# Graph attention in four-stage steps: the scaled accumulator joins the sum on TensorE, ScalarE writes the sum back, and the operations of a step stand in another order

### Which function is being tuned?

```python
def _L0_gnn_ref(inputs, conv_weights, attn_l, attn_r, h_bias, edge_src, edge_dst, edge_type):
    feat_all = jnp.einsum('ni,rhid->rnhd', inputs, conv_weights)
    feat_src_e = feat_all[edge_type, edge_src]
    feat_dst_e = feat_all[edge_type, edge_dst]
    el = jnp.sum(feat_src_e * attn_l[edge_type], axis=-1)
    er = jnp.sum(feat_dst_e * attn_r[edge_type], axis=-1)
    e = jax.nn.leaky_relu(el + er, negative_slope=LEAKY_SLOPE)
    m = jax.ops.segment_max(e, edge_dst, num_segments=N_NODES)
    ex = jnp.exp(e - m[edge_dst])
    denom = jax.ops.segment_sum(ex, edge_dst, num_segments=N_NODES)
    alpha = ex / denom[edge_dst]
    h = jax.ops.segment_sum(alpha[..., None] * feat_src_e, edge_dst, num_segments=N_NODES)
    return h.reshape(N_NODES, OUT_FEAT) + h_bias
```

### Which lines change?

TensorE adds `shrunk` itself: a matmul with the fp32 identity as weights adds it into `psum` as the last of the group's sum. ScalarE copies `psum` to `acc`, where VectorE added. The rest of the diff is order. The table names the work of each engine in a step by stage (the number is the stage).

| engine | before | after |
|---|---|---|
| VectorE | 1 ert, 0 onehot, 1 ers, 4 add to acc, 3 f, 1 z, 2 tmax, 1 e, 2 mparts high, mnew, mparts low, drop, 1 e low, 2 below | 1 ert, ers, z, 0 onehot, 1 e, 3 f, 2 tmax, 1 e low, 2 mnew, mparts high, drop, mparts low, below |
| ScalarE | 3 ex, 1 codes, 3 f column, products k=2, 3 keep, 0 onehotT, 3 products k=3, 1 e high, 3 shrunk, 1 eT | 3 ex, f column, products k=2, 4 copy to acc, 1 codes, 0 onehotT, 1 e high, 3 products k=3, shrunk, 2 keep, 1 eT |
| TensorE | 0 pT, 3 sums k=0,1, 0 terms, 3 sums k=2,3, 2 pme, 1 pE, 1 pmax | 0 pT, 3 sums k=0,1,2, 0 terms, 3 sums k=3, 1 pE, 2 pme, 3 add shrunk, 1 pmax |

```diff
@@ VectorE
-                if 4 in parts:
-                    bin4 = bin_of(dve, g4)
...
-                if 4 in parts:
-                    dve.wait_ge(sum_ready, g4 + 1)
-                    dve.wait_ge(shrunk_ready, (g4 + 1) * HEADS)
-                    v.tensor_tensor(flat(flat(acc[:, bass.ds(bin4, 1), :, :], "p a b c -> p a (b c)")), flat(shrunk[:, :, :]), psum[:, 0:HEADS * H1], ALU.add).then_inc(acc_done, 1)
@@ ScalarE
+                if 4 in parts:
+                    bin4 = bin_of(act, t - 4)
                 if 3 in parts:
...
+                    products(ON_DVE)
+                if 4 in parts:
+                    g = t - 4
+                    act.wait_ge(sum_ready, g + 1)
+                    nc.scalar.activation(flat(flat(acc[:, bass.ds(bin4, 1), :, :], "p a b c -> p a (b c)")), psum[:, 0:HEADS * H1], ACT.Copy).then_inc(acc_done, 1)
...
                 if 3 in parts:
                     g = t - 3
+                    for k in range(ON_DVE + 1, K):
+                        products(k)
                     wait_positive(act, acc_done, g)
                     act.wait_ge(keep_ready, g + 1)
+                    wait_positive(act, sum_ready, g)
                     for h in range(HEADS):
                         nc.scalar.activation(shrunk[:, h, :], flat(acc[:, bass.ds(bin3, 1), h, :]), ACT.Copy,
                                              scale=keep[s3][:, h:h + 1]).then_inc(shrunk_ready, 1)
+                if 2 in parts:
+                    g = t - 2
+                    act.wait_ge(drop_ready, g + 1)
+                    wait_positive(act, shrunk_ready, (g - 3) * HEADS)
+                    nc.scalar.activation(keep[s2][:, :], drop[:, :], ACT.Exp).then_inc(keep_ready, 1)
@@ TensorE
-                        ins = nc.tensor.matmul(psum[:, 0:HEADS * H1], oh[s3][:, k, :], flat(f[(u - 3) % 2][:, k, :, :]), start=(k == 0), stop=(k == K - 1))
-                    return ins
+                        ins = nc.tensor.matmul(psum[:, 0:HEADS * H1], oh[s3][:, k, :], flat(f[(u - 3) % 2][:, k, :, :]), start=(k == 0), stop=False)
...
-                    sums(g, range(ON_DVE))
+                    sums(g, range(ON_DVE + 1))
...
-                    sums(t - 3, range(ON_DVE, K)).then_inc(sum_ready, 1)
+                    sums(t - 3, range(ON_DVE + 1, K))
...
+                if 3 in parts:
+                    pe.wait_ge(shrunk_ready, (t - 2) * HEADS)
+                    nc.tensor.matmul(psum[:, 0:HEADS * H1], c["ident"][:, :], flat(shrunk[:, :, :]), start=False, stop=True).then_inc(sum_ready, 1)
```

More of the change, by code:

```diff
@@ L1100, in step @@
                                     typ[:, bass.ds(g1 * K, K), :].unsqueeze(2).broadcast_to([P, K, HEADS, RELS]), ALU.mult).then_inc(picked, 1)
+                if 1 in parts:
+                    dve.wait_ge(picked, g1 + 1)
+                    v.tensor_reduce(ers[:, :, :], ert[:, :, :, :], AX.X, ALU.add).then_inc(ers_ready, 1)
+                if 1 in parts:
+                    dve.wait_ge(got_s[s1], ((i + 1) if u else i) * 16 * K)
+                    dve.wait_ge(ers_ready, g1 + 1)
+                    v.tensor_tensor(z[:, :, :], ers[:, :, :], got[s1][:, :, D:FW], ALU.add).then_inc(z_ready, 1)
                 if 0 in parts:
@@ L1106, in step @@
                                     dest.unsqueeze(2).broadcast_to([P, K, P]), ALU.is_equal).then_inc(oh_ready, 1)
-                if 4 in parts:
-                    bin4 = bin_of(dve, g4)
                 if 1 in parts:
-                    dve.wait_ge(picked, g1 + 1)
-                    v.tensor_reduce(ers[:, :, :], ert[:, :, :, :], AX.X, ALU.add).then_inc(ers_ready, 1)
-                if 4 in parts:
-                    dve.wait_ge(sum_ready, g4 + 1)
-                    dve.wait_ge(shrunk_ready, (g4 + 1) * HEADS)
-                    v.tensor_tensor(flat(flat(acc[:, bass.ds(bin4, 1), :, :], "p a b c -> p a (b c)")), flat(shrunk[:, :, :]), psum[:, 0:HEADS * H1], ALU.add).then_inc(acc_done, 1)
+                    dve.wait_ge(z_ready, g1 + 1)
+                    v.scalar_tensor_tensor(out=e[s1][:, :, :], in0=z[:, :, :], scalar=SLOPE, in1=z[:, :, :], op0=ALU.mult, op1=ALU.max).then_inc(e_done, 1)
                 if 3 in parts:
@@ L1121, in step @@
                                     ex[:, 0:n, :].unsqueeze(3).broadcast_to([P, n, HEADS, HD]), ALU.mult).then_inc(f_ready, 1)
[L1122 to L1125, removed]
                 if 2 in parts:
@@ L1129, in step @@
                 if 1 in parts:
-                    dve.wait_ge(z_ready, g1 + 1)
-                    v.scalar_tensor_tensor(out=e[s1][:, :, :], in0=z[:, :, :], scalar=SLOPE, in1=z[:, :, :], op0=ALU.mult, op1=ALU.max).then_inc(e_done, 1)
+                    dve.wait_ge(high, g1 + 1)
+                    v.tensor_tensor(at[1], e[s1][:, :, :], at[0], ALU.subtract).then_inc(e_ready, 1)
                 if 2 in parts:
@@ L1134, in step @@
                     wait_positive(dve, me_ready, g2)
+                    running_maximum(mnew[s2][:, :], mnew_ready)
                     running_maximum(mparts[:, 0, :], m_high)
-                    running_maximum(mnew[s2][:, :], mnew_ready)
-                    dve.wait_ge(m_high, g2 + 1)
                     dve.wait_ge(mnew_ready, g2 + 1)
-                    v.tensor_tensor(mparts[:, 1, :], mnew[s2][:, :], mparts[:, 0, :], ALU.subtract).then_inc(m_ready, 1)
                     wait_positive(dve, keep_ready, g2)
@@ L1142, in step @@
                                            op0=ALU.add, op1=ALU.subtract).then_inc(drop_ready, 1)
-                if 1 in parts:
-                    dve.wait_ge(high, g1 + 1)
-                    v.tensor_tensor(at[1], e[s1][:, :, :], at[0], ALU.subtract).then_inc(e_ready, 1)
+                    dve.wait_ge(m_high, g2 + 1)
+                    v.tensor_tensor(mparts[:, 1, :], mnew[s2][:, :], mparts[:, 0, :], ALU.subtract).then_inc(m_ready, 1)
                 if 2 in parts:
@@ L1188, in products @@
                                              scale=ex[:, k, h:h + 1]).then_inc(last_ready, 1)
+                if 4 in parts:
+                    bin4 = bin_of(act, t - 4)
                 if 3 in parts:
                     g = t - 3
-                    bin3 = bin_of(act, g)
                     act.wait_ge(below_ready, g + 1)
@@ L1196, in step @@
                     nc.scalar.activation(ex[:, :, :], below[:, :, :], ACT.Exp).then_inc(ex_ready, 1)
+                    wait_positive(act, sum_ready, g - 1)
+                    nc.scalar.activation(f[(u - 3) % 2][:, :, :, HD], below[:, :, :], ACT.Exp).then_inc(col_ready, 1)
+                    act.wait_ge(ex_ready, g + 1)
+                    act.wait_ge(got_s[s3], ((i + 1) if u == 3 else i) * 16 * K)
+                    products(ON_DVE)
[3 more added lines that the diff above has]
+                    nc.scalar.activation(flat(flat(acc[:, bass.ds(bin4, 1), :, :], "p a b c -> p a (b c)")), psum[:, 0:HEADS * H1], ACT.Copy).then_inc(acc_done, 1)
                 if 1 in parts:
@@ L1201, in step @@
                                          ACT.Copy).then_inc(codes_ready, 1)
[L1202 to L1213, removed]
                 if 0 in parts:
@@ L1218, in step @@
                 if 3 in parts:
-                    for k in range(ON_DVE + 1, K):
-                        products(k)
+                    bin3 = bin_of(act, t - 3)
                 if 1 in parts:
@@ L1269, in step @@
                     ins.then_inc(turned, 1)
+                if 0 in parts:
+                    bin0 = bin_of(pe, t)
                 if 3 in parts:
@@ L1274, in step @@
                     pe.wait_ge(f_ready, g + 1)
-                    sums(g, range(ON_DVE))
-                if 0 in parts:
-                    bin0 = bin_of(pe, t)
+                    sums(g, range(ON_DVE + 1))
                 if 0 in parts:
@@ L1286, in step @@
                 if 3 in parts:
-                    sums(t - 3, range(ON_DVE, K)).then_inc(sum_ready, 1)
+                    sums(t - 3, range(ON_DVE + 1, K))
+                if 1 in parts:
+                    g = t - 1
+                    pe.wait_ge(e_ready, g + 1)
+                    pe.wait_ge(codes_ready, g + 1)
+                    wait_positive(pe, eT_ready, g)
+                    for h in range(HEADS):
+                        ins = nc.tensor.transpose(pE[:, h * P:(h + 1) * P], spread[s1][:, h, :], c["identb"][:, :])
+                    ins.then_inc(spread_turned, 1)
                 if 2 in parts:
```

### What did one profiled run look like?

How to read it: one execution, slowest core, us unless ns; L and a number is a source line. 1 busy time by engine, 2 the same in 40 slices (tenths; PEclk the granted TensorE clock), 3 DMA queues, 4 the chain that set the end, 5 groups by cost and what they waited for, 6 DMA issues and landing times. The chain is left out here.

```text
span 3387.7 us, 66486 instructions
## 1 busy us (share of the span) xinstructions
PE 2739.1 (81%) x16490; PEld 2048.5 (60%) x16491; DVE 2135.6 (63%) x5107; ACT 1480.4 (44%) x4487; POOL 2004.6 (59%) x1967
## 2 busy tenths in 40 slices
PE   5499993777777777772699599999999884899996
PEld 1288641445445455451555388888888754798886
DVE  8633573888888888885344588888888745211110
ACT  1222493677777777772233333333333231122221
POOL 3677687577777777767577566666666400244442
PEclk8699996699999999986599699999999985999998
DMA  4444301233333333382000433232332403465654
GB/s 126 138 139 135 98 9 29 71 83 86 87 86 86 86 86 85 83 79 37 9 10 10 145 91 87 85 87 87 87 86 86 70 1 111 121 156 154 160 148 112
DMA packets 199302, 299.19 MB, mean 88 GB/s; under 512 B 55564, under 2 KB 144821, under 8 KB 198518
## 3 DMA queue, kind: packets, MB, share of 16 engines
q0 software_dynamic: 89024, 169.58, 23.1%
q1 hardware_dynamic: 110198, 128.71, 11.8%
HBM read 231.14 MB, written 70.79 MB: 89 GB/s over the span
## 5 line engine op out<-in xcount | busy, mean ns | idle before, releaser
L1024 POOL DMA_INDIRECT att_got<-feat,att_recs x588 | 579.4, 985 | 249.9 <-issue 171.8
L1630 POOL DMA_INDIRECT conv_got<-xtab,conv_rowidx x500 | 484.5, 969 | 276.3 <-DVE conv_msg L1745 158.4
L304 POOL DMA_INDIRECT table<-recs_rec,recs_addr x375 | 402.3, 1073 | 166.1 <-issue 115.8
L1261 PE MATMUL att_psum<-att_f,att_onehot 128*128 128x260 f32 x1176 | 392.4, 464 | 79.4 <-DVE att_f L1120 79.4
L1685 PE MATMUL conv_pf<-conv_wf,conv_act 128*128 128x256 f32 x2000 | 453.3, 379 | 0.0
L1685 PEld LDWEIGHTS conv_pf<-conv_wf,conv_act 128*128 128x128 f32 x2000 | 380.1, 190 | 64.8 <-issue 0.3
L1651 ACT ACTIVATE conv_act<-conv_p,conv_bf 128x512 f32<-128x512 f32 x250 | 158.3, 684 | 496.6 <-PE conv_p L1677 496.5
L1128 DVE TENSOR_REDUCE att_tmax<-att_pmax 128x4 f32<-128x2048 f32 x147 | 335.7, 2283 | 1.8 <-PE att_pmax L1309 1.8
L304 POOL DMA_INDIRECT table<-l0a_rec,l0a_addr x237 | 239.8, 1012 | 135.5 <-issue 75.3
L1261 PEld LDWEIGHTS att_psum<-att_f,att_onehot 128*128 128x128 f32 x1176 | 236.7, 223 | 128.6 <-issue 59.5
L2139 PE MATMUL moe_p<-moe_xT,rt_w 128*128 128x128 f32 x2368 | 289.1, 281 | 26.0 <-DMA rt_w<-in_L_ffn_w 15.8
(11 more groups left out here) (399 smaller groups left out, 4990.1 us busy)
## 6 DMA issues: line engine op xcount, KB each, us to landing
rt_w<-in_L_ffn_w SPq DMA_DIRECT2D x96, 512.0 KB, 4.1
feat<-l0a_feat_out SPq DMA_DIRECT2D x30, 1040.0 KB
att_got<-feat,att_recs POOLq DMA_INDIRECT x588
conv_got<-xtab,conv_rowidx POOLq DMA_INDIRECT x500
xtab<-ln_row SPq DMA_DIRECT2D x60, 128.0 KB, 1.7
table<-recs_rec,recs_addr POOLq DMA_INDIRECT x469, 2.1
table<-l0a_empty SPq DMA_DIRECT2D x50, 120.0 KB
conv_recs<-table SPq DMA_DIRECT2D x1, 5568.0 KB
```

Source lines behind the costliest of these rows:

```text
L304: self.nc.gpsimd.indirect_dma_start(out=self.table, out_offset=bass.IndirectOffsetOnAxis(ap=self.addrs[:, j:j + 1], axis=0), in_=self.recs ...
L1024: nc.gpsimd.indirect_dma_start(out=got[u][:, k, :], out_offset=None, in_=feat, in_offset=bass.IndirectOffsetOnAxis(ap=words[:, (g * K + k ...
L1261: ins = nc.tensor.matmul(psum[:, 0:HEADS * H1], oh[s3][:, k, :], flat(f[(u - 3) % 2][:, k, :, :]), start=(k == 0), stop=(k == K - 1))
L1630: nc.gpsimd.indirect_dma_start(out=got[g % 3][:, k, :], out_offset=None, in_=xtab, in_offset=bass.IndirectOffsetOnAxis(ap=rowidx[:, g * K ...
```

### How long did it take before?

| | before |
|---|---|
| time, median of 3 runs | 3389.21 us |
| time of the profiled execution itself | 3389.43 us |
| its span in the profile | 3387.7 us |
| mean granted TensorE clock | 0.898 of full speed |
| TensorE matmul, busy over the span | 2739.1 us (81%) |
| VectorE | 2135.6 us (63%) |
| ScalarE | 1480.4 us (44%) |
| GpSimd | 2004.6 us (59%) |

### What did the forecast say?

VectorE's chain was taken to bound the attention stage; 0.43 us less about 0.25 saves 0.18 us a step, over 147 steps 26 us, so 3389 becomes 3363 us, 8 times in 10 between 3328 and 3400 us.

### Faster or slower?

The kernel now needs 0.72% more time.

The changed kernel took 3411.29 us (median of 9 runs, 3403.52 to 3418.1) against 3387.78 us for the kernel before (median of 10 runs). The ratio is 1.0072, with a 95% interval of 1.0059 to 1.0085: it is slower by 24 us. The span of its profiled execution is 3412.9 us.

The account below looks back on a forecast made before the run.

Parts of the forecast that it names:

- VectorE's chain sets the step: Attention stage: VectorE, busy 88.6% of 1000 to 1100 us, sets the 6.3 us step through one chain of operations.
- 0.43 us saved by the addition: VectorE in the attention stage: the change takes the addition, 0.43 us a step, from its chain.
- 0.25 us given back by the new order: VectorE: back-to-back ert, ers, z cost 0.1 to 0.2 us, `below` waits for pme behind pE; about 0.25 us taken.
- ScalarE and TensorE would fit into the step: Attention stage: ScalarE rises from 5.0 to 5.4 us, TensorE from 4.8 to 5.4; both fit into 6 us, little slack.
- GpSimd limits the gain: GpSimd in the attention stage: of 970 us it waits only 63 us for products, 0.47 us a step, limiting the gain.
- The strongest way to the other side, 3415 us: TensorE's sums wait for ScalarE's copy, pme ends 0.2 us late, step 6.5 us; slower by over 0.2% had chance 0.23.

### Why was the prediction wrong?

The change was forecast at 3363 us, faster by 26 us, and the kernel took 3411 us, slower by 24 us, outside the range of 3328 to 3400 us. The main cause is where z and e were put on VectorE: with the same accumulator on TensorE and ScalarE, and only z and e moved from in front of the one-hot matrix and the products to behind them, the kernel took 3362.79 us, ratio 0.9939 to the kernel before (the changed kernel's is 1.0072). The second cause is on TensorE, where pE was put ahead of pme: with pme in front again and nothing else changed the kernel took 3398.75 us, ratio 1.0039. Both put back together were not run.

The names: ert and ers pick and add up the destination's score of each edge, z adds the source's score from the gathered row, e is z behind the leaky relu, f the gathered rows times the exponentials, which TensorE sums, `below` e less the node's maximum, for which it waits for TensorE's pme, and pE the transpose of the scores, the first step towards the next maximum.

**VectorE's chain sets the step: right for plain steps only.** The forecast took all steps as one kind and had no term for those in which TensorE is slow. Of 120 steady steps of the kernel before, 25 had a mean granted clock of about 0.75, at half clock for about half of their length, and there TensorE's queue sets the step. A stretch of the sum in a plain step and one in a low-clock step of the changed kernel, windows view (the clock is the third number from the end):

```profile
720.00:723.00 3.00, 2.56 (x22) 1.32 (x20) 2.12 (x11) 2.69 (x12) 2.39 (x3) 1.00 0.29 72
724.29:727.20 2.91, 2.90 (x11) 2.13 (x12) 2.64 (x6) 2.49 (x11) 2.27 (x3) 0.50 0.34 87
```

These are the two levels, 2.4 and 1.2 GHz. The Trainium skill, TensorE: Matmul & The Clock Gate, Part 1, gives these two states, and a third of 1.95 GHz once three cores of a die run dense matmuls; the trace, of one core, agrees with 1.00 and 0.50. The sum of a group takes 2.23 us at the one and 3.77 us at the other. A low-clock step cost 0.69 us over a plain one before the change and 1.29 us after it, as TensorE had pE ahead of pme and started its sum later behind the maximum. Over 26 steps against 25 that is 16.4 us of the 19.8 us by which the 120 steps grew, and the first eight steps, at the low clock as well, added 4.1 us. With pme put back in front of pE the cost was 1.05 us, there were 11 such steps and the first eight took 2.9 us less. The forecast also held that ScalarE and TensorE would fit into the step. In the mean from 700 to 1400 us they do, busy 5.35 us (4.99 before, 5.4 forecast) and 5.08 us (4.84 before, 5.4 forecast) of a step; the mean hides the steps at half clock, in which TensorE's queue does not fit.

**0.43 us saved by the addition less 0.25 us given back by the new order, 0.18 us a step: both terms were mis-sized.** Plain steps went from 6.045 to 6.016 us, 0.03 us and not 0.18 (0.11 in steps with the loop's turn). Counted from start to start, the addition had held its place for 0.34 us. The new order took it back in three places (medians of some 110 steps, 680 to 1400 us): the start of z came 0.39 us after that of ers, where the addition, which doesn't need ers, had come after 0.21; ers came 0.33 after ert, where the one-hot matrix had come after 0.25; and z before the one-hot matrix cost 0.24 where before the maximum it had cost 0.09. That is 0.41 us, more than the 0.34, and 0.13 came back as e follows the one-hot matrix after 0.61 where ers had followed it after 0.74. e itself, now ahead of the maximum, adds 0.09, and the stretch from the maximum to `below` became 0.07 shorter: 0.04 us saved in all by these medians. Why z costs 0.24 us ahead of the one-hot matrix, which does not read it, is not shown. With z and e behind the products the pairs are apart, `below` to maximum took 2.34 us in place of 2.54, and the plain step 5.823 us. The Trainium skill, VectorE: DVE Perf Modes, The DRAIN you can't avoid, measured eight copies in a row and found that a semaphore after each cost nothing extra. Here the same ers is followed after 0.39 us by z, which waits for it, and after 0.22 us by the one-hot matrix, which doesn't; the measurement decides for this chain.

**GpSimd limits the gain: right as a bound, but not the whole of it.** The forecast took GpSimd for a floor under the step. An earlier z also takes time away from the gathers: z starts 1.54 us before the maximum where it had started 0.09 us before it. z waited 11.6 us for gathered rows from 700 to 1400 us, in a row that the kernel before does not have in that stretch, and 11 steps cost 9.3 us. With GpSimd's record sends taken out of the steps 4.5 us of the 9.3 were left. The floor itself is real: with z late the steps became shorter, 6.10 us in the mean, and 11 steps waited for gathers again, 15.9 us together.

**The strongest way to the other side, 3415 us: the right end of the chain, the wrong gate.** It had TensorE's queue end 0.2 us late in every step because its sum waits for ScalarE's copy. The changed kernel's TensorE waited for f (55.2 us from 700 to 1400 us) and not for the copy; the step grew by a late queue in the low-clock steps alone, by 0.6 us each (1.29 less 0.69). With the accumulator moved in the old order the sum did wait for the copy, 150.9 us, and that kernel took 3467.12 us; with the new order and the addition left on VectorE, ahead of f, it took 3615.89 us. So the move needs a reordering, and one piece of this one, the place of z and e, makes it a loss.

**What stays open.** Why some steps are granted the low clock, and so why the place of z and e changed their number. There were 25 in 120 before, 26 in the changed kernel, 4 with z and e late and 11 with pme first. TensorE's idle time ahead of the one-hot transpose does not sort them: from 700 to 1400 us it was 87.1 us in the changed kernel, 38.5 us with z and e late, but 31.3 us with pme first. Whether a wait for gathered rows brings one on is not settled either. In the changed kernel 10 of 12 steps with such a wait were followed by a low-clock step, without sends 5 of 8, with pme first 8 of 24 (and those 8 are most of its 11), with z and e late none of 11, though three of these were followed by steps that hold a short stretch at it (mean clocks 0.60, 0.84 and 0.84); and the kernel before had 25 low-clock steps and no such wait. So it is neither needed nor enough.

### What carries over to other kernels?

Sort the steps of a pipelined loop by length before pricing a change: the mean hides a class of steps, here one in five, in which another engine sets the pace, and an order that costs nothing in plain steps can nearly double the price of those (0.69 to 1.29 us here). When an operation leaves a busy in-order engine, look at what then stands next to what: short operations put side by side with those that read their results took back nearly all of the 0.34 us that was won, and the same operations in another order kept 0.2 us of it. And the place of a short operation deserves a run of its own: two of 0.17 us, moved behind the products, were worth 48.5 us. That was not because the waits for gathered rows went, as they took 15.9 us of the 120 steps with z late and 9.3 us with z early.

### What did the runs show of the hardware?

- TensorE's granted clock changes the price of an order: the same eight fp32 records took 2.23 us at clock 1.00 and 3.77 us at 0.50, and the number of low-clock steps went from 26 to 4 in 120 when two short VectorE operations changed place, with no TensorE work taken away. That the order acts on the number of such steps is shown; by what path is not.
- Keeping the addition on VectorE between e and f, ahead of the products that TensorE waits for, left TensorE at a mean granted clock of 0.66 and put 104 of 120 steps at a mean clock of 0.80 or less: with an operation of 0.42 us put back into the chain, and the copy and the identity product gone, the mean step grew by 1.6 us (8.08 us against 6.48).
- Two VectorE operations start 0.39 us apart where the second needs the first (ers, z) and 0.22 us apart where it does not (ers, onehot), with the same first operation of 0.29 us. z carries a second wait, for its gathered rows.
